# Loading the expert tiles' rows by transposing DMAs instead of turning them on TensorE

## The diff under test

The items EX on TensorE and ScalarE are gone. SyncE issues for each tile four transposing DMAs, one for each half (high and low) and each 128 features, each 256 rows by 128 float16 values of `xs` straight into `xT`, which has four buffers instead of two. A fifth DMA loads the last two words of each row, of which the second is the gate, into `gate` (eight buffers). A row of a tile sits in another place than before, so the store to `ys` writes single rows of 256 values instead of two adjoining ones. The rows of a tile are asked for up to four tiles ahead, as soon as EU of the tile four before is done. The word EX leaves the list of users of the three PSUM banks in turn.

```diff
--- before.py
+++ after.py
@@ -324,7 +323,7 @@
     asked_x, asked_w, after = 0, 0, {}
     seen_x = seen_w = 0
     for kind, item, s in PROGRAM["SP"]:
-        if item[:2] == "EX":
+        if item[:2] == "EU":
             seen_x = number(item) + 1
         elif item[:2] == "ED":
             seen_w = number(item) + 1
@@ -332,7 +331,7 @@
             continue
         ready = s.n if item == "PF" else s - AVAILABLE
         xs, ws = [], []
-        while asked_x < min(NTILES, seen_x + (3 if asked_x >= LATE_TILES else 2)) and HI[TILE_GROUP[asked_x]] <= ready:
+        while asked_x < min(NTILES, seen_x + 4) and HI[TILE_GROUP[asked_x]] <= ready:
             xs.append(asked_x)
             asked_x += 1
         while asked_w < min(NTILES, seen_w + (4 if asked_w >= LATE_TILES else 3)) and HI[TILE_GROUP[asked_w]] <= ready:
@@ -357,6 +356,7 @@
 
 
         xs = nc.dram_tensor("xs", (ROWS, ROW), F32).ap()
+        xs16 = xs.bitcast(F16)
         ys = [nc.dram_tensor(f"ys{g}", (NTL[g] * TS, D), F32).ap() for g in range(len(GROUPS))]
         wexp = nc.dram_tensor("wexp", (NE + 1, P, 2 * ECOLS), F16).ap()
         shs = nc.dram_tensor("shs", (NB, P, NT * D), F32).ap()
@@ -406,8 +406,8 @@
         y = sb("y", [P, NT, D], F32)
         shd = sb("shd", [P, 2, NT, D], F32)
         x1d = sb("x1d", [P, NT, D], F32)
-        xt = sb("xt", [P, 4, 2, ROW], F32)
-        xT = sb("xT", [P, 2, 2, KT, TS], F16)
+        gate = sb("gate", [P, 8, 2, 2], F32)
+        xT = sb("xT", [P, 4, 2, KT, TS], F16)
         gel = sb("gel", [P, 2, KT * TS], F32)
         eh_h = sb("eh_h", [P, 2, KT * TS], F16)
         eh_l = sb("eh_l", [P, 2, KT * TS], F16)
@@ -448,13 +448,6 @@
         ends = sb("ends", [1, 2, NE], I32)
 
         psum = ctx.enter_context(nc.psum_tensor("psum", [P, 8 * L], F32))
-
-        def rows_at(t):
-            k = X_SLOT[t][0]
-            if k < 4:
-                return xt[:, k, :, :]
-            return qS[:, :, :, :].rearrange("p a b c -> p (a b c)").bitcast(F32)[:, (k - 4) * 2 * ROW:(k - 3) * 2 * ROW
-                                                                               ].rearrange("p (u d) -> p u d", u=2)
 
         def weights_at(t):
             k = W_SLOT[t][0]
@@ -525,7 +518,8 @@
         tab_step = sem("tab_step")
         scat = sem("scat")
         padded = sem("padded")
-        x_in = [sem(f"x_in{k}") for k in range(9)]
+        x_in = [sem(f"x_in{k}") for k in range(4)]
+        g_in = [sem(f"g_in{k}") for k in range(8)]
         gate_put = sem("gate_put")
         w_in = [sem(f"w_in{k}") for k in range(7)]
         y_out = [sem("y_out0"), sem("y_out1")]
@@ -579,8 +573,14 @@
                     sp.wait_ge(scat, SCAT * (HI[g] + 1))
                     sp.wait_ge(padded, 16 * (NE * (g + 1) + 1))
                 row = sp.value_load(tab[0:1, g % 2, 0, t - T0[g]:t - T0[g] + 1], min_val=0, max_val=ROWS - TS)
-                sp.dma_start(rows_at(t), xs[bass.ds(row, TS), :].rearrange("(p u) d -> p u d", u=2)
-                             ).then_inc(x_in[X_SLOT[t][0]], 16)
+                for part in range(2):
+                    for kt in range(KT):
+                        c = (part * KT + kt) * P
+                        sp.dma_start_transpose(xT[:, t % 4, part, kt, :], xs16[bass.ds(row, TS), c:c + P]
+                                               ).then_inc(x_in[t % 4], 16)
+                sp.dma_start(gate[:, t % 8, :, :],
+                             xs[bass.ds(row, TS), D - 1:ROW].rearrange("(u p) c -> p u c", u=2)
+                             ).then_inc(g_in[t % 8], 16)
 
             def load_weights(t):
 
@@ -669,7 +669,7 @@
                     t = number(item)
                     wait_emptied(sp, s, item)
                     i = t - T0[TILE_GROUP[t]]
-                    sp.dma_start(ys[TILE_GROUP[t]][i * TS:(i + 1) * TS, :].rearrange("(p u) d -> p u d", u=2),
+                    sp.dma_start(ys[TILE_GROUP[t]][i * TS:(i + 1) * TS, :].rearrange("(u p) d -> p u d", u=2),
                                  yt[:, t % 2, :, :]).then_inc(y_out[t % 2], 16)
                 if item == "PF":
                     g = GROUP_OF[s.n]
@@ -679,10 +679,10 @@
                         sp.dma_start(xs[bass.ds(end, TS), :], xs[SPARE:SPARE + TS, :]).then_inc(padded, 16)
                 rows, weights = LOADS.get((s.n if item == "PF" else -1, item), ([], []))
                 for t in rows:
-                    if X_BEFORE[t] is not None:
-                        wait_emptied(sp, s, f"ED{X_BEFORE[t]}")
-                    elif t >= LATE_TILES:
-                        sp.wait_ge(scoresT_full, NA * NB)
+                    if t >= 4:
+                        wait_filled(sp, s, f"EU{t - 4}")
+                    if t >= 8:
+                        wait_emptied(sp, s, f"ED{t - 8}")
                     load_rows(t)
                 for t in weights:
                     if W_BEFORE[t] is not None:
@@ -877,30 +877,17 @@
                     for t in range(NT):
                         last = nc.tensor.transpose(half[0:H, t * P:(t + 1) * P], mcols[:, t, :], ident16[:, :])
                     last.then_inc(sig, 1)
-                elif item[:2] == "EX":
-                    t = number(item)
-                    pe.wait_ge(x_in[X_SLOT[t][0]], 16 * X_SLOT[t][1])
-                    dst, sig = claim(s, item)
-                    dst = dst.bitcast(F16)
-                    for part in range(2):
-                        for kt in range(KT):
-                            for u in range(2):
-                                c = (part * KT + kt) * TS + u * P
-                                last = nc.tensor.transpose(dst[:, c:c + P],
-                                                           rows_at(t)[:, u, 0:D].bitcast(F16)[:, part * D + kt * P:part * D + (kt + 1) * P],
-                                                           ident16[:, :])
-                    last.then_inc(sig, 1)
                 elif item[:2] == "EU":
                     t = number(item)
                     pe.wait_ge(w_in[W_SLOT[t][0]], 16 * W_SLOT[t][1])
-                    wait_emptied(pe, s, f"EX{t}")
+                    pe.wait_ge(x_in[t % 4], 64 * (t // 4 + 1))
                     dst, sig = claim(s, item)
                     w = weights_at(t)
                     for m in range(2):
                         last = three(dst[:, m * TS:(m + 1) * TS],
                                      [(w[:, kt * HR + m * P:kt * HR + (m + 1) * P],
                                        w[:, ECOLS + kt * HR + m * P:ECOLS + kt * HR + (m + 1) * P],
-                                       xT[:, t % 2, 0, kt, :], xT[:, t % 2, 1, kt, :]) for kt in range(KT)])
+                                       xT[:, t % 4, 0, kt, :], xT[:, t % 4, 1, kt, :]) for kt in range(KT)])
                     last.then_inc(sig, 1)
                 elif item[:2] == "ED":
                     t = number(item)
@@ -1006,11 +993,6 @@
                             act.wait_ge(ew_out[e % 3], 16 * (e // 3))
                         A(wbuf[:, e % 3, 0:ECOLS], flat(shd[:, e % 2, :, :]), ACT.Identity, scale=WS
                           ).then_inc(ew_hi, 1)
-                elif item[:2] == "EX":
-                    t = number(item)
-                    wait_filled(act, s, item)
-                    A(xT[:, t % 2, :, :, :].rearrange("p a b c -> p (a b c)"), bank(s, item).bitcast(F16), ACT.Identity
-                      ).then_inc(done(s, item), 1)
                 elif item[:2] == "EU":
                     t = number(item)
                     wait_filled(act, s, item)
@@ -1023,11 +1005,12 @@
                 elif item[:2] == "ED":
                     t = number(item)
                     wait_filled(act, s, item)
+                    act.wait_ge(g_in[t % 8], 16 * (t // 8 + 1))
                     if t >= 2:
                         act.wait_ge(y_out[t % 2], 16 * (t // 2))
                     for u in range(2):
                         last = A(yt[:, t % 2, u, :], bank(s, item)[:, u * D:(u + 1) * D], ACT.Identity,
-                                 scale=rows_at(t)[:, u, D:ROW])
+                                 scale=gate[:, t % 8, u, 1:2])
                     last.then_inc(done(s, item), 1)
 
             def exps(s, m):
@@ -1315,9 +1298,8 @@
                 dve.wait_ge(pos_step, s.count(3, 3))
                 if g >= 2:
                     last = T0[g - 1]
-                    for k in range(9):
-                        if any(X_SLOT[t][0] == k for t in range(last)):
-                            dve.wait_ge(x_in[k], 16 * max(n for q, n in X_SLOT[:last] if q == k))
+                    for k in range(4):
+                        dve.wait_ge(x_in[k], 64 * ((last + 3 - k) // 4))
                     for k in range(7):
                         if any(W_SLOT[t][0] == k for t in range(last)):
                             dve.wait_ge(w_in[k], 16 * max(n for q, n in W_SLOT[:last] if q == k))
```

(3 more changed lines are left out.)

## The program it belongs to

```python
x = x + layernorm(attention(layernorm(x)))          # (32, 512, 256) float32
xf = layernorm(x).reshape(-1, 256)
shared = silu(xf @ sw1) * (xf @ sw3) @ sw2            # sw1, sw3: 256x512, sw2: 512x256
s = sigmoid(xf @ router_w.T)                          # 8 experts
_, idx = top_k(s + router_bias, 2)
gates = s[idx] / (s[idx].sum() + 1e-9)
h = gelu(einsum('nd,edh->neh', xf, ew1))              # 256 -> 256, for each expert
y = einsum('neh,ehd->ned', h, ew2)                    # 256 -> 256
routed = sum of y over the two experts chosen, weighted by gates
x = x + layernorm(shared + routed)
```

## Where the time went without the edit

| what | value |
|---|---|
| time, median of 3 (lowest to highest) | 3405.32 us (3399.08 to 3405.84) |
| the profiled execution | 3413.2 us, span 3411.4 us |
| TensorE busy | 2949.0 us (86%) |
| VectorE busy | 2553.0 us (75%) |
| ScalarE busy | 2333.5 us (68%) |
| GpSimd busy | 1979.1 us (58%) |
| mean DMA rate | 136 GB/s, 464.78 MB in 232155 packets |

### Profiler output for the unedited kernel

How to read it: one execution, slowest core, us unless ns; L and a number is a source line. 1 busy time by engine, 2 the same in 40 slices (tenths; PEclk the granted TensorE clock), 3 DMA queues, 4 the chain that set the end, 5 groups by cost and what they waited for, 6 DMA issues and landing times. The chain is left out here.

```text
span 3411.4 us, 63128 instructions
## 1 busy us (share of the span) xinstructions
PE 2949.0 (86%) x21952; PEld 1433.0 (42%) x21952; DVE 2553.0 (75%) x5316; ACT 2333.5 (68%) x3058; POOL 1979.1 (58%) x2097
## 2 busy tenths in 40 slices
PE   3788889999999999999999999999999999984630
PEld 1223334444444444444444444444444444443420
DVE  6789988888788887888788888888788877631111
ACT  0455557877788877887788877887788778862430
POOL 4144434545466666766666656666676666664455
PEclk7889999999999999999999999999999999996865
DMA  3123224443455555555654445554655454455863
GB/s 104 38 76 106 69 69 142 123 124 101 132 139 139 151 146 153 157 154 146 173 153 139 136 144 142 153 162 131 175 160 156 128 153 140 136 152 163 237 160 88
DMA packets 232155, 464.78 MB, mean 136 GB/s; under 512 B 35488, under 2 KB 120352, under 8 KB 230816
## 3 DMA queue, kind: packets, MB, share of 16 engines
q1 hardware_dynamic: 182256, 390.85, 37.9%
q0 software_dynamic: 49152, 67.27, 9.7%
q10 hardware_dynamic: 432, 2.63, 0.2%
HBM read 270.42 MB, written 155.66 MB: 125 GB/s over the span
## 5 line engine op out<-in xcount | busy, mean ns | idle before, releaser
L1538 DVE TENSOR_REDUCE negm<-psum 128x2 f32<-128x1024 f32 x1024 | 1235.0, 1221 | 256.8 <-PE psum L774 242.1
L1040 ACT ACTIVATE probs<-psum 128x1024 f32<-128x1024 f32 x1024 | 1034.6, 1025 | 526.8 <-PE psum L788 518.3
L801 PE MATMUL psum<-probs,vaug 128*32 128x512 f32 x4096 | 559.4, 617 | 1.0 <-ACT probs L1040 0.9
L1192 POOL DMA_INDIRECT shd<-ys,places x256 | 400.0, 1562 | 193.8 <-DMA shd<-shs 78.0
L774 PE MATMUL psum<-kS,qS 48*128 48x512 f16 x2048 | 394.9, 395 | 98.2 <-DVE negm L1538 87.7
L788 PE MATMUL psum<-qS,kS 50*128 50x512 f16 x2048 | 388.7, 387 | 33.4 <-DVE negm L1538 18.0
L1178 POOL DMA_INDIRECT xs<-xr,slots x256 | 256.3, 1001 | 179.0 <-DVE xr L1501 110.4
L1144 POOL CAST eh_h<-gel 128x512 f16<-128x512 f32 x161 | 102.3, 636 | 323.3 <-ACT gel L1019 322.7
L774 PEld LDWEIGHTS psum<-kS,qS 48*128 48x128 f16 x2048 | 96.5, 93 | 456.4 <-DVE negm L1538 210.0
L1106 POOL TENSOR_TENSOR rstd<-veps,minus_half 128x4 f32<-128x4 f32 x128 | 135.6, 1059 | 248.1 <-DVE veps L1220 248.0
L717 PE MATMUL psum<-xT,wbuf 128*128 128x256 f16 x1932 | 242.2, 276 | 17.2 <-DMA wbuf<-wexp 17.0
(11 more groups left out here) (186 smaller groups left out, 6167.8 us busy)
## 6 DMA issues: line engine op xcount, KB each, us to landing
wbuf<-wexp SPq DMA_DIRECT2D x161, 512.0 KB, 4.7
ys<-yt SPq DMA_DIRECT2D x184, 256.0 KB, 3.1
xt<-xs SPq DMA_DIRECT2D x161, 257.0 KB, 4.1
xs<-xs SPq DMA_DIRECT2D x64, 257.0 KB, 3.4
xin<-x_dram SPq DMA_DIRECT2D x32, 512.0 KB
qS<-rot_h SPq DMA_DIRECT2D x256, 64.0 KB
kS<-rot_h SPq DMA_DIRECT2D x256, 64.0 KB
x<-x_dram SPq DMA_DIRECT2D x32, 512.0 KB, 6.7
```

The lines of the kernel that those rows point to most:

```text
L801: last = mm(pv[32 * j:32 * j + 32, :], vaug[:, s.n % 2, kt, 4 * g + j, :], probs[:, n % 2, j, :], start=(kt == 0), stop=(kt == 3))
L1040: A(flat(probs[:, n % 2, 2 * p:2 * p + 2, :]), pair(("C", s.n, m)), ACT.Exp, scale=SM).then_inc(exp_done, 1)
L1192: nc.gpsimd.indirect_dma_start(out=shd[:, n % 2, t, :], out_offset=None, in_=ys[g], in_offset=bass.IndirectOffsetOnAxis(ap=places[:, n, k ...
L1538: V.tensor_reduce(negm[:, qt, :, j], pair(("A", seq, n)).rearrange("p (a b) -> p a b", b=L), axis=AX.X, op=ALU.max, negate=True).then_inc( ...
```

## Timing with the edit

Slower: a run takes 11.7% more time than it did.

The changed kernel took 3802.53 us (median of 4, 3795.42 to 3815.77) against 3405.58 us for the kernel before (median of 4): a ratio of 1.1171, 95% interval 1.1145 to 1.1198. It is 397 us slower.

A forecast was written before the change was run, and what follows sets the result against it. The prediction took TensorE to bound the kernel under attention and nearly full DMA to limit the last 23 tiles. It summed 3405 - 75 + 110 to about 3440 us, with a range of 3310 to 3680 us.

The forecast's parts named there:

- TensorE bounds the stretch under attention, so 75 of 100 us are gained: 161 tiles under attention: removing eight transposes a tile frees some 100 us of a binding TensorE, 75 us counted as gained.
- The price of the new DMAs is the time of their small pieces on the DMA engines: Each tile: 1024 runs and 256 gate reads cost 4.5 us of all 16 engines, where 128 long packets cost 0.9.
- the rival by which the blocks move at nearly the rate of the plain load: Last tiles: crossbar nearly matches the plain load (257 KB in 4.1 us), nothing more is paid; 3325 us; chance of faster 0.38.
- The last 23 tiles cost 110 us more: Last 23 tiles, no attention to hide under, DMA nearly full: 4 to 5 us a tile, about 110 us on top.
- The one way to a longer time that I named: Under attention: at the full 0.11 us a piece, DMA fills up and waits for q and k copies appear.

## Looking back

### Why the prediction was wrong

**The main cause.** Every transposing DMA held SyncE for 1.16 us while it was issued, and there were four of them a tile, with a fifth DMA for the gates: 5.07 us a tile instead of 0.35. SyncE issues nearly all DMAs of this kernel in one fixed order, so what stood behind them went out late: the row maxima and k copies of attention, and the weights. TensorE waited 152.1 us for the maxima instead of 0.9, while ordinary transfers, once issued, landed as soon as before (the weights after 4.4 us instead of 4.7). With the transposing DMAs replaced by one plain load, and nothing else changed, the kernel took 3455.74 us instead of 3802.53: 347 of the 397 us are theirs. That issue time alone does this shows in two runs: ten DMAs of 128 bytes ahead of the plain load, 2.52 us of issue time a tile, raised the time by 192 us, and two transposing DMAs in place of half of the load, 2.32 us more, raised it by 157 us. For all four, 3.99 us more than with the plain load, these rates give an estimate of 270 to 305 of the 347 us. The other 40 to 80 us are left open: the loss may grow faster as SyncE's list fills, or the transposing DMAs may cost something beyond their issue.

**The second cause.** The other 50 us came from the order. The new code asks for rows four tiles ahead and waits for the first matrix product of the tile just in hand, with SyncE's later copies behind that wait. Asking three tiles ahead brought the kernel with plain loads from 3455.74 to 3405.77 us, and the changed kernel to 3747.31 us.

**TensorE bounds the stretch under attention, so 75 of 100 us are gained: wrong, and this is a step that failed by itself.** TensorE was busy 96% there, and I took busy for binding. With seven of eight transposes left out of the kernel before, and all waits and copies kept, TensorE's busy time fell by 64 us and the time to a ratio of 0.9962 (0.9941 to 0.9983), which is 13 us. Three quarters of the 64, the share that I had counted on, would be 48. Most of the rest turned into idle time of TensorE, which grew from 462 to 510 us; its waits for VectorE's maxima, for one, grew from 87.7 to 98.2 us. What sets the pace in TensorE's place was not tested. The other part of the missing gain is the DMA that loads the gates: with plain loads and three tiles ahead, leaving it out from the ninth tile on took the kernel from 3405.77 to 3385.82 us.

**The price of the new DMAs is the time of their small pieces on the DMA engines: wrong, the step that cost the most.** I put some 3.6 us of all 16 engines on each tile. The queue's time rose by 0.84 us a tile, and the DMA share under attention stayed at 0.53 to 0.54 while the kernel slowed down. The same rows in 1024 plain pieces of 256 bytes took 5 us more over the whole kernel than in long ones. The Trainium skill, page "Advanced Engine Details and Errata", section "X-Bar Transpose (TRN2)", says that transposing DMAs are as fast as regular ones. For the moving of data the trace comes near it: with the transposing DMAs the queue's packets took 1448 us of all 16 engines, with the plain loads in their place 1341, so 0.58 us a tile more. For the engine that issues them it does not agree, at 1.16 us against 0.35 us for the plain load. So the rival by which the blocks move at nearly the rate of the plain load had the data about right, and its 3325 us were missed all the same. The term that I left out of the sum altogether was this issue time, 5.07 us a tile, and with it the order of SyncE's list. It could not be read from the trace of before, as that has no such DMA, but how much stood behind it on SyncE could.

**The last 23 tiles cost 110 us more: the sign was right, the size was off, and the reason was wrong.** From the last tile under attention to the last tile of all the kernel lost 68 us. The 23 tiles themselves took 102 us more, and the gap ahead of them 34 less; that the 102 lie close to my 110 is luck, as the DMA share was 0.69 between 3500 and 3600 us, not full. In the chain of waits between 3540 and 3640 us half of the time is the issuing of transposing DMAs. Under attention, where I had counted on a gain, it lost 327 us.

**The range, 3310 to 3680 us, was too narrow on the slow side.** The one way to a longer time that I named was a full set of DMA engines under attention, with late q and k copies. Such copies did come late, but behind the issuing engine.

### What to carry to other kernels

Count what an engine that issues DMAs must issue, in time and in order, as for any other engine: a DMA form with a longer issue time delays everything behind it in the list, however small its data. Before work is put on such a list, look for what stands behind it and how soon that is needed; the same goes for a wait that is put there, where asking one tile less ahead gave 50 us back. And a TensorE that is busy 96% of the time is no proof that its work is what the time consists of; leaving that work out of the old kernel says what it is worth, here 13 us for 64 us of busy time.

### What the runs showed of the hardware

The time in which SyncE is held by a DMA depends on its form more than on its bytes. A transposing DMA of 256 rows by 128 float16 values, 64 KB, held it for 1.16 us (median of 736), the plain load of a tile's rows of 257 KB in float32 for 0.35 us, nearly the same rows as float16 in the new buffer for 0.63 us, and 128 bytes to a fixed place for 0.25 us. The Trainium skill, page "VectorE: DVE Perf Modes", section "The three transpose paths", gives 1309 ns for a 128x128 bf16 transpose on the DMA crossbar and 390 ns on TensorE. Here no run shows the crossbar's own duration. On TensorE the trace does not agree: one float16 transpose of that size took 0.22 us, and eight of them one behind the other 0.62 us, less than 0.08 us each.

With the waits the clock fell too. The clock of TensorE granted under attention fell from 0.99 to 0.94. In 20 us in which TensorE stood still once for 6.89 us, and was busy for 13.11 us, it was 0.74. Right behind that wait it was 0.50, which is the lower of its two levels, 1.2 GHz, and 4 us later 1.00, the upper one, 2.4 GHz:

```profile
1534.00:1536.00 2.00, 2.00 (x11) 1.35 (x10) 0.00 (x0) 1.02 (x1) 0.52 (x1) 0.50 0.87 309
1538.00:1540.00 2.00, 2.00 (x12) 0.64 (x11) 1.51 (x2) 0.57 (x1) 0.00 (x0) 1.00 0.24 34
...
1520.00:1540.00 20.00, 13.11 (x66) 5.46 (x63) 9.16 (x9) 4.32 (x6) 8.86 (x10) 0.74 0.77 176
```

In the last 23 tiles the first product's matmuls took 421 ns in the median, and 273 ns before:

```profile
L717 PE MATMUL psum<-xT,probs x276: 272/421/421, 3438.5 to 3671.4; 128*128 128x256 f16 x138
```

Over the whole kernel TensorE was busy for 2949.0 us before and 2948.2 after, although its transposes, 114 us, were gone: the same matmuls took some 113 us more. How much of the 397 us is this and how much the waits themselves was not separated.
